# A six-block transformer in one kernel: the second norm and the scan's projections made chunk by chunk inside the first attention's loop, the last attention made chunk by chunk inside the last stage

## Chip, cores and metric

One core of a Trainium2 chip. The metric is device time of the whole kernel in microseconds (us), the median of three runs.

## What is computed

`x` is (32, 64, 128): 32 sequences of 64 rows. The context is (32, 128, 96). Each of six steps adds its result to `x`, with a layer norm ahead of it:

```python
x = x + xattn0(_layernorm(x), ctx)     # 16 heads of 64, keys and values from ctx
x = x + scan(_layernorm(x))            # proj = x @ W_xproj + b; delta = softplus(proj[:, :128])
                                       # h = exp(delta * A) * h + delta * B * x ; y = sum(h * C) + Dp * x
                                       # 16 states; then y @ W_out + b_out
x = x + experts(_layernorm(x))         # 2 of 8 experts, and the normed x itself
x = x + xattn1(_layernorm(x), ctx)     # 16 heads of 8
x = x + attn(_layernorm(x))            # one head, scores triu'd, softmax
x = x + tree_attn(_layernorm(x))       # q, k, v each from a tree of 16 leaf MLPs (hard routing), softmax
```

In the last step the attention is within each sequence of 64 rows and needs q, k and v of that sequence alone. All arithmetic that matters here is in float32; the scan's B and C are split into three bf16 parts whose sum is the float32 value.

## The kernel before

The 2048 rows of `x` lie in SBUF as `T` = 16 tiles of 128 rows, and in `CH` = 4 chunks of `CT` = 4 tiles (512 rows, 8 sequences). Every engine has its own instruction stream, written by hand, and engines meet at semaphores (`S_(name)`). Between stages stands `end_phase` (L263), a barrier: each of the five queues drains and waits for the others. `ps(n)` is PSUM bank n of 8.

**A norm** is made as follows. VectorE collects statistics per tile (`statistics`, L1071), combines them (`moments`, L1088, six small instructions), ScalarE makes a first inverse root (`inverse_std`, L1540), VectorE refines it (`newton`, L1106, four chained instructions) and writes the normed rows to `xn` (`normalise`, L1120); GpSimd does one tile of each chunk (`layernorm`, L433). TensorE turns them (`norm_transposes`, L559) and ScalarE copies them to `xnT` (`copy_rows`, L1547). For norm 0, ahead of the first attention, chunk 0 is made first and chunks 1 to 3 inside the attention's loop at t = 0, 1, 2. Norm 1, ahead of the scan, is made whole after the barrier.

**The first cross attention** (`xattn0`) runs over t = 0 to 16. In iteration t TensorE makes scores of tile t (L635), turns the weights of tile t-1 (L653, banks 4 and 5), makes queries of later tiles (L617), values (L669, banks 4 to 6) and the output projection (L682, bank 7) of tile t-1. VectorE takes maxima (L1164), copies queries (L1156) and half of the turned weights (L1173), makes reciprocals (L1182), copies value sums (L1190), adds to `x` (L1201) and takes its statistics. ScalarE copies the other half (L1587) and does the exponentials (L1577). GpSimd multiplies the weights by the reciprocals in two halves a tile (`normalise0`, L444).

**Ahead of the scan**, after the barrier: norm 1; per chunk a product with `wx` for delta (L821) and one for B and C (L824); on ScalarE the magnitude (L1652), the first bf16 part (L1655), the second (L1648) and the softplus (L1662, L1665); on VectorE the floor of delta (L1351), the rest and its copy (L1359, L1362), the third part (L1344), then delta and delta times x (L1370, L1372). GpSimd adds `bout` to all of `x` (L488). TensorE has fillers (`keep_busy`, products whose result nobody reads).

**The scan** has 64 steps k, 16 states times 4 chunks; the first 32 steps use chunks 0 and 1, the others chunks 2 and 3 (`scan_step`). Step k needs on ScalarE `decay(k)` (L1673) and `copy_b(k)` (L1683), on GpSimd the product with `du` (L502), on VectorE the scan (L1381) and for three steps in four the product with C (L1388); GpSimd does the fourth (L496). TensorE spreads B and C over the partitions (L839, L851) and adds up (L869). `decay` and `copy_b` run a few steps ahead, in one queue in the order of the code.

**The last stage** loops over g2 = 0 to 12, chunk c and q, k or v: `hidden(g2)` (L1020, 16 instructions), the relu on ScalarE (L1761), the masking by leaf on VectorE (L1518), `leaves_out(g2-1)` (L1036 for q and k, L1043 for v), copied by VectorE (L1530, L1532). The masks come by DMA (`spread`, L359). After the loop's last `hidden`, all 32 sequences' scores are made (`own_scores`, L946), VectorE does the softmax in two halves (`softmax`, L1447) beside the last leaf sums, and then TensorE turns the weights (L960), ScalarE copies them (L1743), TensorE makes the values (L968) and VectorE adds (L1483), chunk after chunk, each followed by the output DMA of its chunk (L386).

Of the kernel before, what the change touches and what calls it, by code (L numbers as in the profile page):

```python
# [14 lines left out]
P = 128  # L15
# [12 lines left out]
def build(nc, A, out, leaf_rows):  # L28
# [24 lines left out]
    def own_tiles(k):  # L53

        return CT if k == 0 else CT - 1
# [5 lines left out]
    with ExitStack() as ctx:  # L61
# [33 lines left out]
        pool = sb("pool", [P, 22528])  # L95
# [55 lines left out]
        delta = at(0, (2048,))  # L151
        du = at(2048, (2048,))
# [6 lines left out]
        bcs = at(15360, (2048,), 96, BF16)  # L159
        bcr = [at(16384 + 512 * n, (512,), 32) for n in range(2)]  # L160
        bcm = [at(17408 + 256 * n, (512,), 32, BF16) for n in range(2)]
        tmp = [at(18432 + 512 * n, (512,)) for n in range(4)]
# [27 lines left out]
        eqz = at(12352, (T, S))  # L190
        amx = sb("amx", [P, T])
# [16 lines left out]
        selT = sb("selT", [96, T * P])  # L208
# [25 lines left out]
        def norm_bank(k, c):  # L234

            return (4 if c else 2) if k == 0 else c % 2
# [154 lines left out]
        def _(g):  # L391
# [41 lines left out]
            def layernorm(k):  # L433

                g.wait_ge(S_("ln_r"), k + 2)
# [62 lines left out]
            for k in range(STEPS):  # L498
                n, c = scan_step(k)
                g.wait_ge(S_("sc_bn"), k + 1)  # L500
# [4 lines left out]
            weighted(STEPS - 2)  # L505
            end_phase(g, 1)
# [41 lines left out]
            g.wait_ge(S_("lf_o"), 3 * CH - 1)  # L548
            g.memset(pd, 0.0).then_inc(S_("pd_zero"), 1)  # L549
# [3 lines left out]
        def _(pe):  # L553
# [5 lines left out]
            def norm_transposes(k, chunks=range(CH)):  # L559

                for c in chunks:
# [8 lines left out]
                    tr.then_inc(S_("ln_tr"), 1)  # L570

            def xattn0():
# [68 lines left out]
                def turns(t, g):  # L641
# [4 lines left out]
                    if g < 2:  # L646
                        wait(pe, S_("xa_oev"), 3 * (t - 1) + g + 1)
                        if g == 0:
                            pe.wait_ge(S_("ln_ev"), min(t, CH - 2) + 4)
                    else:  # L650
# [39 lines left out]
                for t in range(T + 1):  # L690
# [13 lines left out]
                    if t < CH - 1:  # L704
                        norm_transposes(0, range(t + 1, t + 2))
# [105 lines left out]

            keep_busy(4, 8)
            norm_transposes(1)
            pe.wait_ge(ld["scan"], 16 * 7)
            pe.wait_ge(S_("ln_ev"), 2 * CH + 2)
            pe.wait_ge(S_("ddp"), 1)
            for c in range(CH):
                xc = xnT[:, CW * c:CW * c + CW]
                if c >= 2:
                    pe.wait_ge(S_("sc_d0"), c - 1)  # L820
                pe.matmul(ps(c % 2), wx[:, 0:D], xc, start=True, stop=True).then_inc(S_("sc_dp"), 1)  # L821
                if c >= 2:
                    pe.wait_ge(S_("sc_r1"), c - 1)
                pe.matmul(ps(2 + c % 2)[0:32, :], wx[:, D:D + 32], xc, start=True, stop=True).then_inc(S_("sc_bc"), 1)  # L824
            keep_busy(4, 14)
            pe.wait_ge(S_("sc_hi"), CH)
            pe.wait_ge(S_("sc_mid2"), CH)
            pe.wait_ge(S_("sc_lo"), CH)
            pe.wait_ge(S_("g1"), 7)
            pe.wait_ge(S_("sc_t"), CH)  # L830
            pe.wait_ge(S_("sc_d0"), CH)

            def spread_b(k):
# [3 lines left out]
                n, c = scan_step(k)  # L837
                wait(pe, S_("sc_bn"), k - 1)
# [20 lines left out]
            def add_up(m):  # L859

                if m < 0:
                    return
                if m % HALF == 0:
                    skip(m // HALF)
# [7 lines left out]
            for k in range(4):  # L872
                spread_b(k)
                if k == 1:
                    keep_busy(4, 10)
            for k in range(STEPS + 4):
                spread_c(k)
# [68 lines left out]
            def own_scores(half):  # L946
# [5 lines left out]
                mm.then_inc(S_("at_sc"), 1)  # L952

# [97 lines left out]
            for g2 in range(3 * CH + 1):  # L1051
# [5 lines left out]
                if g2 == 3 * CH:  # L1057

                    pe.wait_ge(S_("lf_oev"), 3 * CH - 1)
                    pe.wait_ge(S_("lf_h"), NB * 3 * CH)  # L1060
                    own_scores(0)
                    own_scores(1)
                if g2:
                    leaves_out(g2 - 1)
            pe.wait_ge(S_("lf_oev"), 3 * CH)
            attend(1)
# [3 lines left out]
        def _(dve):  # L1070
# [57 lines left out]
            def layernorm(k):  # L1128

                moments(k + 1, slice(0, T), T * (k + 1))  # L1130
                newton(k + 1, slice(0, T))
                dve.wait_ge(S_("ln_r"), k + 2)
                for c in range(CH):
                    normalise(k, c)

            def xattn0():
# [73 lines left out]
                for t in range(T + 1):  # L1210
                    for g in range(4):
                        maximum(t, g)
                    if t == 0:
                        newton(1, slice(CT, T))
                        for c in range(3):
                            output_weights(c)
# [13 lines left out]
                    add(t - 1)  # L1230

# [101 lines left out]
            layernorm(1)  # L1333
            dve.wait_ge(ld["scan"], 16 * 7)
            dve.tensor_scalar(ddp[:], ident[:], dp[:, 0:1], None, ALU.mult).then_inc(S_("ddp"), 1)
            for k in range(2):
                dve.memset(abar(k)[:, 0:CW:S], 0.0).then_inc(S_("sc_zero"), 1)
            dve.wait_ge(S_("ln_ev"), 2 * CH + 2)

            def third(c):  # L1340

# [498 lines left out]
```

## Time and profile before

| | us |
|---|---|
| median of 3 runs | 832.43 (830.26 to 833.3) |
| the profiled execution | 835.41 |
| its span, first to last instruction | 833.7 |

| engine | busy us | share of the span |
|---|---|---|
| TensorE (PE) | 766.0 | 92% |
| VectorE (DVE) | 504.4 | 61% |
| ScalarE (ACT) | 415.9 | 50% |
| GpSimd (POOL) | 318.9 | 38% |

```profile
PE   8889999999877898988897899997889999999997
DVE  5766575665547999996255677776465423323334
ACT  2635364553627788862101999994425224324221
POOL 1356432323331999983603688885010000000000
PEclk9999999999989899999598899999899999999999
```

Each digit is a fortieth of the span, 20.8 us, and tells the busy share in tenths; PEclk is TensorE's granted clock. The first attention fills slices 1 to 11, norm 1 and the projections slices 12 and 13, the scan 14 to 18, the last stage the slices from 30 on. A TensorE product in float32 shows as more than one instruction. A row with "x2" stands for two instructions in a row; the brackets tell how long the engine was idle before, and what released it.

### The profile page before, as it was taken

What the parts mean: (1) busy time and instruction counts of PE and PEld (TensorE: products, weight loads), DVE (VectorE), ACT (ScalarE), POOL (GpSimd) and SP (SyncE); (2) the same over time, 40 slices, a digit from 0 to 9 for tenths busy, and PEclk for the clock granted to TensorE, in tenths of its full rate; (3) what the DMA queues carried; (4) which work ended last, traced back from release to release, by engine and by line L of the source; (5) the groups of instructions that cost most, each with busy time, mean ns of one, the idle gap of its engine ahead of it and who ended that gap; (6) DMA issues with size and microseconds to landing.
All of it is one profiled execution on the core that took longest, in us unless ns stands there. A gap on an engine that the chain in (4) does not pass through costs nothing. (4 is left out here: it accounts for less than half of the span.)

```text
span 833.7 us, 17409 instructions
## 1 busy us (share of the span) xinstructions
PE 766.0 (92%) x6719; PEld 473.0 (57%) x6719; DVE 504.4 (61%) x944; ACT 415.9 (50%) x1434; POOL 318.9 (38%) x245
## 2 busy tenths in 40 slices
PE   8889999999877898988897899997889999999997
PEld 5678888888651333334364566664544464554646
DVE  5766575665547999996255677776465423323334
ACT  2635364553627788862101999994425224324221
POOL 1356432323331999983603688885010000000000
PEclk9999999999989899999598899999899999999999
DMA  7311533120000000001000000000005534233301
GB/s 190 86 26 48 126 100 99 33 72 13 2 1 1 0 0 1 1 1 50 1 1 0 2 3 2 4 3 11 1 1 108 113 72 79 53 69 81 51 1 51
DMA packets 24365, 32.49 MB, mean 39 GB/s; under 512 B 3466, under 2 KB 18554, under 8 KB 24122
## 3 DMA queue, kind: packets, MB, share of 16 engines
q1 hardware_dynamic: 24282, 31.36, 16.1%
q8 instruction: 54, 0.88, 0.4%
q14 instruction: 29, 0.24, 0.1%
HBM read 29.91 MB, written 1.44 MB: 38 GB/s over the span
## 5 line engine op out<-in xcount | busy, mean ns | idle before, releaser
L1761 ACT ACTIVATE pool<-bank,b 128x512 f32<-128x512 f32 x96 | 66.0, 687 | 117.3 <-PE bank L1020 117.3
L448 POOL TENSOR_TENSOR pool<-pool,rs 128x1024 f32<-128x1024 f32 x32 | 60.7, 1897 | 129.2 <-DVE rs L1182 129.2
L1617 ACT ACTIVATE pool<-bank,nmx 128x128 f32<-128x128 f32 x256 | 89.6, 409 | 9.3 <-DVE nmx L1265 7.9
L1577 ACT ACTIVATE pool<-bank,nmx 128x128 f32<-128x128 f32 x256 | 89.8, 422 | 0.1
L502 POOL TENSOR_TENSOR pool<-pool 128x512 f32<-128x512 f32 x64 | 79.3, 1271 | 16.9 <-DVE pool L1372 16.9
L1020 PE MATMUL bank<-xnT,w 128*128 128x512 f32 x192 | 84.9, 593 | 0.0
L1381 DVE TENSOR_TENSOR_SCAN pool<-bank,pool 128x512 f32<-128x512 f32 x64 | 76.2, 1211 | 1.4 <-POOL pool L502 1.4
L549 POOL MEMSET pool<- 128x2048 f32 x1 | 1.8, 1805 | 191.9 <-PE bank L1036 191.9
L465 POOL TENSOR_TENSOR pool<-pool,rs 128x1024 f32<-128x1024 f32 x32 | 60.6, 1896 | 28.9 <-DVE rs L1291 28.5
L1577 ACT ACTIVATION_READ_ACCUMULATOR pool<-bank,nmx 128x1 f32 x256 | 67.3, 263 | 0.0
L869 PE MATMUL bank<-pool,ident 128*128 128x512 f32 x128 | 64.8, 592 | 0.0
L1617 ACT ACTIVATION_READ_ACCUMULATOR pool<-bank,nmx 128x1 f32 x256 | 63.8, 250 | 0.0
L1164 DVE TENSOR_REDUCE nmx<-bank 128x4 f32<-128x512 f32 x64 | 39.7, 683 | 37.5 <-PE bank L635 37.5
L1587 ACT COPY pool<-bank 128x512 f32<-128x512 f32 x32 | 17.2, 589 | 89.0 <-PE bank L653 89.0
L1020 PEld LDWEIGHTS bank<-xnT,w 128*128 128x128 f32 x192 | 36.3, 190 | 43.9 <-issue 43.8
L1036 PE MATMUL bank<-pool,w 128*128 128x512 f32 x128 | 58.7, 613 | 0.0
L1265 DVE TENSOR_REDUCE nmx<-bank 128x4 f32<-128x512 f32 x64 | 42.1, 682 | 25.2 <-PE bank L744 25.2
L1673 ACT ACTIVATE bank<-pool,amin 128x504 f32<-128x504 f32 x64 | 43.8, 685 | 18.5 <-DVE pool L1381 18.0
L682 PE MATMUL bank<-N,pool 128*128 128x128 f32 x384 | 47.1, 280 | 2.7 <-DVE pool L1190 2.7
L635 PE MATMUL bank<-pool 32*128 32x128 f32 x1536 | 48.7, 280 | 0.9 <-DVE pool L1156 0.9
L682 PEld LDWEIGHTS bank<-N,pool 128*128 128x128 f32 x384 | 44.1, 192 | 9.4 <-issue 9.4
L669 PE MATMUL bank<-pool,cx 128*32 128x256 f32 x768 | 44.9, 381 | 3.8 <-DVE pool L1173 3.8
(201 smaller groups left out, 1494.6 us busy)
## 6 DMA issues: line engine op xcount, KB each, us to landing
pool<-in_ctxT SPq DMA_DIRECT2D x32, 192.0 KB, 4.4
pool<-leaf_rows SPq DMA_DIRECT2D x12, 512.0 KB, 9.4
bselb<-leaf_rows SPq DMA_DIRECT2D x12, 512.0 KB, 10.1
cx<-in_ctx SPq DMA_DIRECT2D x8, 192.0 KB, 2.4
ctxT<-in_ctxT SPq DMA_DIRECT2D x1, 1536.0 KB, 10.9
x_sb<-in_x SPq DMA_DIRECT2D x4, 256.0 KB, 9.8
w<-in_q_w SPq DMA_DIRECT2D x2, 512.0 KB, 4.1
w<-in_k_w SPq DMA_DIRECT2D x2, 512.0 KB, 3.8
```

Source lines behind the costliest of these rows:

```text
L448: g.tensor_tensor(own, own, rs[:, t % 2, 8 * half:8 * half + 8, None].broadcast_to([P, 8, KEYS]), ALU.mult).then_inc(S_("xa_norm"), 1)
L465: g.tensor_tensor(own, own, rs1[:, t % 2, 8 * half:8 * half + 8, None].broadcast_to([P, 8, KEYS]), ALU.mult).then_inc(S_("x1_norm"), 1)
L502: g.tensor_tensor(bxs[k % 4], bn[k % 4], du[:, CW * c:CW * c + CW], ALU.mult).then_inc(S_("sc_bx"), 1)
L635: mm = pe.matmul(ps(g)[:, P * (2 * u + s2):P * (2 * u + s2) + P], qm[pair % 2][r, c, 4 * S * b4 + P * s2:4 * S * b4 + P * s2 + P], ctx4[pa ...
L682: mm = pe.matmul(ps(7)[:, 0:P], O2[:, c, s, :], N[:, c, s, :], start=(c == 0 and s == 0), stop=(c == 2 and s == 3))
L869: pe.matmul(ps(4 + m % 2), ident[:], hc[scan_slot(m)], start=False, stop=m % HALF >= HALF - 2).then_inc(S_("sc_acc"), 1)
L1020: pe.matmul(ps(n % 4), w1[:, w, P * k:P * k + P], xnT[:, CW * c:CW * c + CW], start=True, stop=True).then_inc(S_("lf_pre"), 1)
L1036: mm = pe.matmul(o, w2[:, w, k, :], hT[g2 % 2][:, k, :], start=False, stop=(k == NB - 1))
L1381: dve.tensor_tensor_scan(hs[scan_slot(k)], abar(k), bxs[k % 4], 0.0, ALU.mult, ALU.add).then_inc(S_("sc_h"), 1)
L1577: ex = act.activation(prob[t % 2][:, h, :], ps(g)[:, P * j:P * j + P], ACT.Exp, bias=nmx[:, h:h + 1], accum_out=sm[:, t % 2, h:h + 1])
L1617: ex = act.activation(prob1[t % 2][:, h, :], ps(g)[:, P * m:P * m + P], ACT.Exp, bias=nmx1[:, h:h + 1], accum_out=sm1[:, t % 2, h:h + 1])
L1761: act.activation(hT[g2 % 2][:, k, :], ps(n % 4), ACT.Relu, bias=b1[:, w, k:k + 1]).then_inc(S_("lf_h"), 1)
```

## The change

**Norm 1 and the projections move into `xattn0`.** For chunks c = 0 to 2, iterations t = 5+4c to 8+4c carry one step each: 0 moments and inverse root, 1 newton, normalise and transposes, 2 the delta product with magnitude and floor, 3 the B/C product with softplus, delta and the three bf16 parts. Chunk 3 is made inside the scan: its moments ahead of step 0, the rest behind scans 0 to 6. VectorE now does all four tiles of a chunk in norm 1. The transposes and products use bank 4, and the next iteration's first turn (`turns(t-1, 0)`) waits until that bank is free (`free_late`). The tables for the scan (`amin`, `ddp`) are made at t = 4 and 5. Delta, du and the B/C parts get their own places in SBUF, `tmp` two buffers instead of four.

**After the attention's barrier** the scan starts at once: fillers and norm are gone, and eight fillers stand ahead of chunk 3's transposes. GpSimd adds `bout` after the scan's last product, in four parts.

**The last attention is made per chunk.** In the loop of the last stage, at g2 = 3c+3 TensorE makes chunk c's scores (bank 6) ahead of `leaves_out`, VectorE and ScalarE its softmax; at g2 = 3c+4 the turns (bank 7), and behind `leaves_out` the values (bank 6) and VectorE's add. Behind the loop are chunk 3's turns, values and add.

The core of the diff (waits and tables of unchanged kind left out):

```diff
+        def late_work(t):
+            c, step = divmod(t - 5, CH)
+            return (c, step) if t >= 5 and c < 3 else (None, None)
...
@@ gpsimd
-            layernorm(1)
-            g.wait_ge(S_("ln_ev"), 2 * CH + 2)
-            g.wait_ge(ld["scan"], 16 * 7)
-            g.tensor_tensor(x[:], x[:], bout[:, None, :].broadcast_to([P, T, D]), ALU.add).then_inc(S_("x_bias"), 1)
-            g.wait_ge(S_("sc_du"), CH)
...
             weighted(STEPS - 2)
+            for c in range(CH):
+                xc = x[:, CT * c:CT * c + CT, :]
+                g.tensor_tensor(xc, xc, bout[:, None, :].broadcast_to([P, CT, D]), ALU.add).then_inc(S_("x_bias"), 1)
...
@@ tensor
+            def free_late(t):
+                c, step = late_work(t)
+                if step == 1:
+                    pe.wait_ge(S_("ln_ev"), CH + c + 3)
+                elif step == 2:
+                    pe.wait_ge(S_("sc_d0"), c + 1)
+                elif step == 3:
+                    pe.wait_ge(S_("sc_r1"), c + 1)
+            def late(t):
+                c, step = late_work(t)
+                if t < CH - 1:
+                    norm_transposes(0, range(t + 1, t + 2))
+                elif step == 1:
+                    norm_transposes(1, range(c, c + 1))
+                elif step == 2:
+                    project_delta(c, 4)
+                elif step == 3:
+                    project_bc(c, 4)
...
                     project(t - 1)
-                    if t < CH - 1:
-                        norm_transposes(0, range(t + 1, t + 2))
+                    late(t)
...
             for k in range(4):
                 spread_b(k)
-                if k == 1:
-                    keep_busy(4, 10)
+            spread_c(0)
+            spread_c(1)
+            keep_busy(5, 8)
+            pe.wait_ge(S_("sc_r1"), 3)
+            norm_transposes(1, range(3, 4))
+            project_delta(3, 5)
+            project_bc(3, 4)
...
                 if g2:
                     leaves_out(g2 - 1)
+                if g2 >= 3 and step == 1:
+                    final_values(c)
+            final_turns(CH - 1)
+            final_values(CH - 1)
...
@@ vector, xattn0
                     for g in range(4):
                         maximum(t, g)
+                    if step == 0:
+                        chunk_moments(c)
...
                     if t < CH - 1:
                         dve.wait_ge(S_("ln_r"), 2)
                         normalise(0, t + 1)
+                    elif step == 1:
+                        chunk_normalise(c)
                     outputs(t - 1, 0)
                     outputs(t - 1, 1)
                     reciprocals(t, 1)
                     outputs(t - 1, 2)
                     add(t - 1)
...
+                    if step == 2:
+                        delta_floor(c, 4)
+                    elif step == 3:
+                        delta_input(c)
+                        rest_bc(c, 4)
+                        third(c)
@@ vector, scan loop
+                if k == 0:
+                    chunk_normalise(3)
...
+                if k == 1:
+                    delta_floor(3, 5)
+                elif k == 2:
+                    rest_bc(3, 4)
+                elif k == 4:
+                    third(3)
+                elif k == 6:
+                    delta_input(3)
@@ scalar, scan
+            copy_b(0)
             decay(0)
+            chunk_std(3)
+            copy_b(1)
             decay(1)
+            copy_b(2)
+            copy_rows(1, 3)
+            magnitude(3, 5)
+            first(3, 4)
             for k in range(STEPS):
+                if k == 2:
+                    second(3)
+                elif k == 3:
+                    softplus(3)
                 copy_b(k + 3)
```

## Rows read from the trace of the kernel before

**Rows 1.** Windows: each engine's busy us in five stretches, granted clock next

```profile
102.00:200.00 98.00, 97.99 (x1468) 83.62 (x1464) 63.02 (x122) 51.15 (x261) 26.55 (x14) 1.00 0.24 68
247.00:251.00 4.00, 3.33 (x4) 0.69 (x4) 0.45 (x1) 1.59 (x4) 3.34 (x1) 0.50 0.00 0
270.00:277.00 7.00, 2.85 (x7) 1.03 (x8) 6.61 (x7) 4.79 (x9) 7.00 (x7) 0.50 0.00 0
283.00:300.00 17.00, 15.69 (x45) 5.68 (x44) 17.00 (x20) 13.88 (x25) 16.74 (x14) 1.00 0.00 0
700.00:810.00 110.00, 110.00 (x353) 55.33 (x351) 36.94 (x21) 38.49 (x56) 0.00 (x0) 1.00 0.30 57
```

**Rows 2.** Timeline of TensorE in the attention loop: start, us, instruction

```profile
57.90 2.92 PE L682 MATMUL bank<-N,pool 128*128 128x128 f32 x24 [1.40 <-DVE pool L1190]
...
107.99 2.80 PE L669 MATMUL bank<-pool,cx 128*32 128x256 f32 x48
...
113.59 2.96 PE L635 MATMUL bank<-pool 32*128 32x128 f32 x96
```

**Rows 3.** Timeline of VectorE in the attention loop

```profile
54.73 2.42 DVE L1125 TENSOR_SCALAR xn<-x_sb,mean,rstd 128x128 f32<-128x128 f32 x4
...
106.56 1.28 DVE L1173 COPY pool<-bank 128x512 f32<-128x512 f32 x2
...
116.62 2.48 DVE L1164 TENSOR_REDUCE nmx<-bank 128x4 f32<-128x512 f32 x4 [2.30 <-PE bank L635]
```

**Rows 4.** Timeline of GpSimd at t = 2

```profile
54.41 1.90 POOL L448 TENSOR_TENSOR pool<-pool,rs 128x1024 f32<-128x1024 f32 x1 [4.22 <-DVE rs L1182]
```

**Rows 5.** Timeline of VectorE between attention and scan, norm 1

```profile
239.80 0.19 DVE L1094 TENSOR_TENSOR lnv<-st 128x16 f32<-128x16 f32 x1 [0.21 <-SPq L266]
...
240.51 0.18 DVE L1103 SCALAR_TENSOR_TENSOR lnv<-lnv 128x16 f32<-128x16 f32 x1
241.36 0.18 DVE L1111 TENSOR_TENSOR lnv<-rstd 128x16 f32<-128x16 f32 x1 [0.68 <-ACT rstd L1545]
...
242.20 1.68 DVE L1125 TENSOR_SCALAR xn<-x_sb,mean,rstd 128x128 f32<-128x128 f32 x6
```

**Rows 6.** Timeline of TensorE: the last projection, the first and third delta product

```profile
235.98 2.94 PE L682 MATMUL bank<-N,pool 128*128 128x128 f32 x24
...
247.68 2.05 PE L821 MATMUL bank<-xnT,wx 128*128 128x512 f32 x2 [0.72 <-issue]
...
253.48 1.13 PE L821 MATMUL bank<-xnT,wx 128*128 128x512 f32 x2
```

**Rows 7.** Timeline: the first magnitude on ScalarE, the first floor on VectorE

```profile
249.76 0.69 ACT L1652 ACTIVATE pool<-bank,bx 128x512 f32<-128x512 f32 x1 [1.82 <-PE bank L821]
...
250.55 0.75 DVE L1351 TENSOR_SCALAR pool<-bank,bx 128x512 f32<-128x512 f32 x1 [4.17 <-ACT pool L1652]
```

**Rows 8.** Timeline of the scan's start: VectorE's scans 0, 6, 7; GpSimd's products

```profile
270.39 2.44 DVE L1381 TENSOR_TENSOR_SCAN pool<-bank,pool 128x512 f32<-128x512 f32 x2 [1.37 <-POOL pool L502]
...
281.24 1.21 DVE L1381 TENSOR_TENSOR_SCAN pool<-bank,pool 128x512 f32<-128x512 f32 x1
...
282.95 1.22 DVE L1381 TENSOR_TENSOR_SCAN pool<-bank,pool 128x512 f32<-128x512 f32 x1
...
269.10 6.16 POOL L502 TENSOR_TENSOR pool<-pool 128x512 f32<-128x512 f32 x5 [16.93 <-DVE pool L1372]
```

**Rows 9.** Timeline of VectorE and GpSimd ahead of the second cross attention

```profile
443.40 0.19 DVE L1094 TENSOR_TENSOR lnv<-st 128x16 f32<-128x16 f32 x1 [0.58 <-SPq L266]
443.50 1.03 DVE L1095 TENSOR_TENSOR lnv<-st 128x16 f32<-128x16 f32 x1
...
443.45 4.09 POOL L457 TENSOR_TENSOR pool<-pool,gmask 128x512 f32<-128x512 f32 x4 [33.50 <-SPq L266]
```

**Rows 10.** Timeline of the end: scores, turns, values and the last add

```profile
811.18 2.09 PE L950 MATMUL bank<-pool 128*64 128x64 f32 x64 [0.78 <-DVE pool L1530]
...
823.63 1.09 PE L960 MATMUL bank<-ident,pool 128*128 128x128 f32 x8 [0.78 <-DVE pool L1532]
...
824.96 2.05 PE L968 MATMUL bank<-pool 128*128 128x128 f32 x16 [0.24 <-ACT pool L1743]
...
830.21 0.69 DVE L1483 TENSOR_TENSOR x_sb<-bank,x_sb 128x512 f32<-128x512 f32 x1 [0.20 <-PE bank L968]
```

More of the change, by code:

```diff
@@ L158, in build @@
         yT = at(13312, (2048,))
[L159 to L162, printed above, removed]
+        bcs = at(22528, (2048,), 96, BF16)
+        bcr = [at(23552 + 512 * n, (512,), 32) for n in range(2)]
+        bcm = [at(24576 + 256 * n, (512,), 32, BF16) for n in range(2)]
+        tmp = [at(25088 + 512 * n, (512,)) for n in range(2)]
         bselb = sb("bselb", [P, 32, P], BF16)
@@ L810, in _ @@
             end_phase(pe, 2)
[L812 to L815, printed above, removed]
+            pe.wait_ge(S_("g1"), 7)
             pe.wait_ge(S_("ddp"), 1)
[L817 to L831, printed above, removed]
             def spread_b(k):
@@ L1519, in _ @@
                                           ALU.mult).then_inc(S_("lf_m"), 1)
[L1520 to L1523 removed]
+                if g2 >= 3 and g2 % 3 == 0:
+                    final_softmax(g2 // 3 - 1)
                 if g2:
@@ L1552, in layernorm, with chunk_std, magnitude, softplus @@
             def layernorm(k):
-                inverse_std(k + 1, slice(0, T))
+                inverse_std(norm_index(k), slice(0, T))
                 for c in range(CH):
                     copy_rows(k, c)
+            def chunk_std(c):
+                inverse_std(2 + c, slice(CT * c, CT * c + CT))
+            def magnitude(c, b):
+                act.wait_ge(S_("sc_dp"), c + 1)
+                wait(act, S_("sc_delta"), c - 1)
+                act.activation(tmp[c % 2], ps(b), ACT.Abs, bias=bx[:, 0:1]).then_inc(S_("sc_t"), 1)
+            def softplus(c):
+                act.wait_ge(S_("sc_t"), c + 1)
+                act.activation(tmp[c % 2], tmp[c % 2], ACT.Exp, scale=-1.0).then_inc(S_("sc_e"), 1)
+                act.wait_ge(S_("sc_e"), c + 1)
+                act.activation(tmp[c % 2], tmp[c % 2], ACT.Ln, bias=onec[:, 0:1]).then_inc(S_("sc_ln"), 1)
+            def first(c, b):
+                act.wait_ge(S_("sc_bc"), c + 1)
+                act.activation(bcs[0:32, CW * c:CW * c + CW], ps(b)[0:32, :], ACT.Identity,
+                               bias=bbc[:, 0:1]).then_inc(S_("sc_hi"), 1)
+            def second(c):
+                act.wait_ge(S_("sc_r1"), c + 1)
+                if c >= 2:
+                    act.wait_ge(S_("sc_lo"), c - 1)
+                act.copy(bcm[c % 2], bcr[c % 2]).then_inc(S_("sc_mid"), 1)
             def xattn0():
@@ L1602, in xattn0 @@
                         exponentials(t, g)
+                    c, step = late_work(t)
                     if t < CH - 1:
                         copy_rows(0, t + 1)
+                    elif t == 4:
+                        act.wait_ge(ld["scan"], 16 * 7)
+                        act.activation(amin[:], alog[:], ACT.Exp).then_inc(S_("sc_a"), 1)
+                        act.wait_ge(S_("sc_a"), 1)
+                        act.mul(amin[:], amin[:], -1.0).then_inc(S_("sc_a"), 1)
+                    elif step == 0:
+                        chunk_std(c)
+                    elif step == 1:
+                        copy_rows(1, c)
+                    elif step == 2:
+                        magnitude(c, 4)
+                    elif step == 3:
+                        softplus(c)
+                        first(c, 4)
+                        second(c)
             def xattn1():
@@ L1752, in _, with final_exponential, final_copy @@
             layernorm(5)
+            def final_exponential(c):
+                act.wait_ge(S_("at_sub"), c + 3)
+                act.activation(scf, scf, ACT.Exp, scale=D_SCALE).then_inc(S_("at_exp"), 1)
+            def final_copy(c):
+                act.wait_ge(S_("at_pt"), c + 5)
+                wait(act, S_("at_y"), c + 4)
+                act.copy(pdTf, ps(7).rearrange("p (a b) -> p a b", b=P)).then_inc(S_("at_ptev"), 1)
             for c in range(CH):
```

225 lines of the change are left out of this document (136 added, 89 removed).

## The prediction

> **What bounds the kernel now.** I read the busy slices first, then the stages in time. In the first cross attention TensorE is busy 97.99 of 98.00 us, in the last stage 110.00 of 110.00, and in the scan VectorE 17.00 of 17 with GpSimd at 16.74 [rows 1]. So in both loops that take new work, TensorE sets the pace, and what is put into them costs its full TensorE time unless something goes out too. What the change can win is the stretch between attention and scan: the last output projection ends at 238.92 [rows 6], the first scan starts at 270.39 and the eighth (k = 7, from where the change adds nothing more) at 282.95 [rows 8]. That is 44.0 us from projection to eighth scan, against which the new path is summed.
>
> **Part 1a: TensorE work put into the attention loop (+5.9).** Three chunks get four transposes each, eight cost 1.09 [rows 10], so 0.5 a chunk; three `wx` products for delta and three for B/C. At full clock two such products take 1.13 as the row has it with its tail [rows 6], 0.87 when others follow. The last B/C product lies behind the last projection and is counted in 1c. 3 x 0.5 + 5 x 0.87 = 5.9. Nothing hides it.
>
> **Part 1b: VectorE work that TensorE waits for (+12.4).** Three places.
> Moments (t = 5, 9, 13) stand between the maxima and the turned-weight copies. Six instructions run from 239.80 to the last at 240.51 [rows 5], 0.9 in all. The second turned copy ends at 107.84 [rows 3] and the value products start at 107.99 [rows 2]: the slack is 0.15, the price 0.75. At t = 9 and 13 the chunk before it leaves `third` behind: after a projection VectorE has add and statistics (0.65), then two delta steps, the rest, `third` and a wait for a ScalarE copy, each of 512 columns and so 0.6 to 0.75 [rows 7], and a short copy between: 4.25 in all. Its idle gap there is 2.30 [rows 3] after those 0.65, together 2.96, and the B/C product widens it to 3.83, so 0.4 spills over. 0.75 + 2 x 1.15 = 3.05.
> Normalise (t = 6, 10, 14) has a twin in the trace: at t = 2 the first norm does it at the same place. Four normalises took 2.42 [rows 3] where six take 1.68 after the barrier [rows 5], since the first waited until GpSimd's 1.90 us product begun at 54.41 was over [rows 4]; TensorE then stood 1.40 before its projection [rows 2]. The new code has four chained newton steps ahead, 241.36 to 242.20 [rows 5]: the first takes the wait for GpSimd, so 1.05 is added, making 2.45. At t = 14 there is no query copy before it and the wait is whole: 2.65. Sum 7.55. Bounds for it: 4.2 (1.40 each, newton hidden) and 9 (3.0 each, a second wait for GpSimd).
> GPSIMD Engine Reference in the Trainium skill, section Specifications, says that VectorE instructions in a 2-port mode or with two SBUF inputs contend with GpSimd for SBUF. It speaks against this change, as the newton and moment steps have two SBUF inputs. The trace agrees: a 16-column step took 1.03 beside GpSimd, its like 0.19 [rows 9]. Without that rule the normalise term would be some 3.1 instead of 7.55.
> Waits for bank 4: TensorE's `free_late` has scores (2.96) [rows 2] to cover ScalarE and VectorE (0.69 and 0.75 [rows 7], with 0.2 of hand-over) except in iteration 16, which has no scores. There it waits until `sc_d0` of chunk 2: 1.8, nothing beside it. Part 1b is 3.05 + 7.55 + 1.8 = 12.4; the loop thus ends 18.2 later.
> What else sits behind these waits: ScalarE's std, copy, magnitude and softplus follow its exponentials, where it is idle some 6 us; `amin`, `ddp` and the wait for the scan loads (long landed) lie in idle time. GpSimd loses its fourth tile to VectorE, which is in the four above. No DMA is moved.
>
> **Part 1c: from the last projection to the eighth scan (-11.4).** Times from the projection's end. The B/C product ends at 0.9, `third(2)` at 4.3, the barrier at 4.5. `spread_b(0)` 4.95, ScalarE's copy 5.6, GpSimd's product 6.9, scan 0 at 6.95 (before: 31.5). Then chunk 3 comes in. Newton and normalise stand behind scan 0 and ahead of scan 1, while GpSimd works on its 1.25 us products [rows 8]: two waits as in [rows 9], done at 11.4 instead of 10.2. Scan 1 ends at 12.6. ScalarE's queue now holds copy, magnitude and `first(3)` ahead of `decay(2)`, and each waits for TensorE in turn: eight fillers and four transposes to 12.95, copy 13.7, delta product 14.7, magnitude 15.5, floor 16.35, B/C product 17.3, first 18.1, copy_b(3) 18.6, decay(2) 19.25. Scan 2, which needs it, starts at 19.3; VectorE has had one floor since 13.2. From there it works nearly without a gap: scans 2 to 6 (five at 1.21 [rows 8], 6.05), four products, rest, copy, third and two delta steps (5.85 at 0.65 to 0.75, the copy 0.4), 0.7 until decay(4), which ScalarE has behind `second(3)`, and 0.7 of waits for GpSimd's products: 13.3, scan 7 at 32.6. 44.0 - 32.6 = 11.4 saved.
> The clock: sparse work let TensorE run at half clock (granted 0.50, the 1.2 GHz level) at 247 to 251 and 270 to 277 [rows 1]; a product took 2.05 there [rows 6]. I take transposes at the low level and the two products at the high one, as the fillers come before. All high gives scan 7 at 31.2 (12.8 saved), and no SBUF waits 29.7 (14.4); all low gives 34.6 (9.4).
> Later edits: the bias moves behind GpSimd's last product. Four parts of 1.25 start near 373.6 on the old axis, the first is needed at 378.4, the last at 382.9: hidden, with 3 us to spare; were it not, the whole would cost about 4. Scan steps from k = 7 and the wait at k = 32 find their data done.
>
> **Part 2: last attention per chunk (-0.15).** The work is the same: 64 score instructions 2.09, transposes 0.54 and values 1.02 a chunk [rows 10]. For three chunks scores, turns and values (6.2) go ahead of the last leaf sums in a loop without TensorE gaps; behind it one chunk's turns, copy, values and add are left, 6.0 to the end of the span instead of 10.9 (the last add starts at 830.21 [rows 10], the span ends 3.5 later). VectorE's softmax fits between the second masking and the leaf sums' end (2.9 of some 5 us), the exponential and copy on ScalarE likewise. 6.2 less the 1.56 of scores that leave the old place is 4.7 in, 4.85 out. Bounds: -1 (the old stalls of 0.78 gone entirely) and +2 (0.2 for each of nine switches).
>
> **Sum.** 5.9 + 12.4 - 11.4 - 0.15 = +6.7, taken as +6.6. The profiled execution took 835.41 with a span of 833.7, so 840.3 and 842.0; the median shown is 832.43, 3.0 below that execution, and becomes 839.0. Bounds of the terms: 1b from 8.5 to 14, 1c from -14.4 to -9.4, part 2 from -1 to +2: together -1.0 to +12.5.
>
> **Rivals.**
> Covered loop, on the other side (0.10): VectorE is busy only 63 of 98 us in the loop [rows 1], so its new work might move into its gaps and TensorE never wait. Then the loop costs 5.9 + 1.8, and with all at high clock the entry saves 12.8: -5.1, with part 2 827.2. It decides as faster once the waits of 1b are under 1 us in sum. Against it stands the 1.40 of rows 2, at the same place.
> Cold entry (0.20): TensorE stays at its low level throughout chunk 3 and the entry saves 9.4 while VectorE's waits for GpSimd take 1.5 more and part 2's switches 1: +11.1, 843.5. The rows at 0.50 speak for it, the fillers against. TensorE: Matmul & The Clock Gate in the Trainium skill (HAM oscillation) warns that idle gaps drop the clock; by that rule this rival is what the sparse entry gives.
> Half price (0.25): the newton steps slip in before GpSimd starts and VectorE catches up after moments; 1b is 8.5, entry 12.2 saved: +2.1, 834.5, no measurable change.
> Entry held up (0.02): the scan starts no earlier, as chunk 3's chain blocks it; +18 or more. Rows 8's path needs only chunks 0 and 1, against it.
>
> **How the numbers follow.** Forecast 0.43, the others as given. 0.5% is 4.2 us, about what a measurement of this kernel can tell from no change: 828.3 to 836.6. Faster 0.10; same 0.27 (half price and a low tail of the forecast); slower 0.63. The range reaches from 831.0 (the lower bounds together, a little beyond) to 845.0 (cold entry and 1.5).
>
> **What would show it.** TensorE idle about 2.5 before the projection at t = 6 and 10, 0.8 before the values at t = 5; attention's last projection near 257; first scan some 7 us after it and scan 2 some 12 after the first; VectorE's normalises above 1 us in the scan; TensorE without gaps from 650 on. I would be wrong if `free_late` waited in other iterations, if VectorE's steps in the loop were as short as beside an idle GpSimd, or if the tail shrank without the leaf loop growing.

## The result and the profile after

The changed kernel took 845.14 us (median of 4, 842.43 to 848.07) against 832.32 for the one before: a ratio of 1.015 with an interval of 1.0124 to 1.0177. It is slower by 12.8 us where 6.6 was forecast, with its median at the far end of the forecast's range (845.0). The profiled execution took 845.03 with a span of 843.2.

TensorE's timeline in the attention loop, changed kernel:

```profile
94.66 1.13 PE L665 MATMUL bank<-xnT,M 128*128 128x256 f32 x4 [0.28 <-DVE pool L1271]
...
95.94 2.80 PE L718 MATMUL bank<-pool,cx 128*32 128x256 f32 x48 [0.16 <-DVE pool L1288]
...
114.05 4.27 PE L731 MATMUL bank<-N,pool 128*128 128x128 f32 x24 [2.25 <-DVE pool L1305]
...
173.41 4.53 PE L731 MATMUL bank<-N,pool 128*128 128x128 f32 x24 [2.26 <-DVE pool L1305]
...
231.91 2.92 PE L731 MATMUL bank<-N,pool 128*128 128x128 f32 x24 [2.15 <-DVE pool L1305]
...
250.24 1.06 PE L702 MATMUL bank<-ident,pool 128*128 128x128 f32 x8 [1.66 <-DVE pool L1219]
251.63 1.71 PE L702 MATMUL bank<-ident,pool 128*128 128x128 f32 x8 [0.33 <-ACT pool L1743]
254.21 4.99 PE L718 MATMUL bank<-pool,cx 128*32 128x256 f32 x48 [0.87 <-DVE pool L1288]
```

TensorE, which never waited in the stretch of [rows 1], now stands 2.25, 2.26 and 2.15 us before the projections of t = 6, 10 and 14, and 1.66 ahead of the first turns in iteration 16, as forecast in place and nearly in size. What was not forecast stands in the second column: three groups of products behind such waits take 4.27, 4.53 and 4.99 us instead of 2.94 and 2.80 [rows 2, 6]. The windows of the changed kernel show why (granted clock behind the POOL column):

```profile
114.00:120.00 6.00, 5.95 (x64) 5.79 (x68) 1.76 (x5) 0.59 (x1) 1.90 (x1) 0.72 1.03 253
248.00:258.00 10.00, 7.14 (x54) 4.21 (x56) 3.26 (x7) 3.01 (x5) 0.00 (x0) 0.69 0.00 0
700.00:810.00 110.00, 110.00 (x403) 57.89 (x402) 42.02 (x34) 40.06 (x60) 0.00 (x0) 1.00 0.32 64
```

In a loop that ran at 1.00 for 98 us [rows 1], the mean over 114 to 120 is 0.72: part of it at the 1.2 GHz level, right behind 2.25 us without a product. The transfers that run there (DMA share 1.03) are not the reason: a second profile of the same kernel, further down, has them at 1.01 with the clock at 1.00.

VectorE in iteration 6 of the changed kernel:

```profile
110.03 1.53 DVE L1180 TENSOR_TENSOR lnv<-rstd 128x4 f32<-128x4 f32 x1
111.59 0.16 DVE L1182 SCALAR_TENSOR_TENSOR lnv<-lnv 128x4 f32<-128x4 f32 x1
111.79 0.17 DVE L1185 TENSOR_SCALAR lnv<-lnv 128x4 f32<-128x4 f32 x1
111.99 0.16 DVE L1187 TENSOR_TENSOR rstd<-rstd,lnv 128x4 f32<-128x4 f32 x1
112.19 1.12 DVE L1194 TENSOR_SCALAR xn<-x_sb,mean,rstd 128x128 f32<-128x128 f32 x4
```

GpSimd at the same time:

```profile
109.64 1.90 POOL L462 TENSOR_TENSOR pool<-pool,rs 128x1024 f32<-128x1024 f32 x1 [8.93 <-DVE rs L1297]
```

The first newton step, on 4 columns, lasts 1.53 us, until GpSimd's product ends at 111.54. The others take 0.16 or 0.17. The rule of the GPSIMD Engine Reference (Specifications) in the Trainium skill, that VectorE instructions with two SBUF inputs contend with GpSimd, agrees with this row.

VectorE at the scan's entry, changed kernel:

```profile
268.95 1.22 DVE L1473 TENSOR_TENSOR_SCAN pool<-bank,pool 128x512 f32<-128x512 f32 x1 [1.78 <-POOL pool L512]
...
270.39 1.19 DVE L1182 SCALAR_TENSOR_TENSOR lnv<-lnv 128x4 f32<-128x4 f32 x1
...
273.04 1.22 DVE L1473 TENSOR_TENSOR_SCAN pool<-bank,pool 128x512 f32<-128x512 f32 x1
...
279.99 1.23 DVE L1473 TENSOR_TENSOR_SCAN pool<-bank,pool 128x512 f32<-128x512 f32 x1 [2.96 <-ACT bank L1818]
...
291.02 0.69 DVE L1482 TENSOR_TENSOR pool<-bank,pool 128x512 f32<-128x512 f32 x1 [2.53 <-PE bank L905]
...
294.06 1.64 DVE L1249 TENSOR_TENSOR pool<-pool,xnT 128x512 f32<-128x512 f32 x1
295.62 2.33 DVE L1473 TENSOR_TENSOR_SCAN pool<-bank,pool 128x512 f32<-128x512 f32 x2
```

These answer to [rows 8]. The last projection ends at 262.08. Counted from there, the first scan starts at 6.9, scan 2 at 17.9 and scan 7 at 33.5 (forecast 6.95, 19.3 and 32.6; scan 7 of the kernel before 44.0). The last scan starts at 386.33 against 372.54.

The end, changed kernel, TensorE, answers to [rows 10]:

```profile
827.16 0.69 PE L1002 MATMUL bank<-pool 128*64 128x64 f32 x16 [0.78 <-DVE pool L1654]
...
837.26 0.60 PE L1011 MATMUL bank<-ident,pool 128*128 128x128 f32 x4
838.54 1.16 PE L1019 MATMUL bank<-pool 128*128 128x128 f32 x8 [0.67 <-ACT pool L1914]
```

From the last turns to the span's end it is 5.9 us instead of 10.1 (823.63 to 833.7 before). From the first hidden product of the last stage to the end it is 207.1 instead of 208.7.

### The profile page after: what moved, and what is told of

It is laid out like the page before. It is cut to its first block and busy times, and to the rows that moved or that the text cites. A ratio compares the mean times of both kernels' runs of the same rounds, so it can differ in the third digit from the quotient of the medians.

```text
span 843.2 us, 17444 instructions
## 1 busy us (share of the span) xinstructions
PE 763.3 (91%) x6695; PEld 471.8 (56%) x6695; DVE 516.9 (61%) x990; ACT 417.6 (50%) x1442; POOL 315.8 (37%) x244
## 5 line engine op out<-in xcount | busy, mean ns | idle before, releaser
L1789 ACT ACTIVATE pool<-bank,nmx 128x128 f32<-128x128 f32 x256 | 89.6, 410 | 8.4 <-DVE nmx L1394 6.7
L731 PE MATMUL bank<-N,pool 128*128 128x128 f32 x384 | 49.9, 290 | 9.4 <-DVE pool L1305 9.4
L731 PEld LDWEIGHTS bank<-N,pool 128*128 128x128 f32 x384 | 46.9, 202 | 16.2 <-issue 16.2
L718 PE MATMUL bank<-pool,cx 128*32 128x256 f32 x768 | 47.1, 394 | 4.2 <-DVE pool L1288 4.2
L665 PE MATMUL bank<-xnT,M 128*128 128x256 f32 x192 | 47.4, 383 | 3.0 <-DVE N L1261 1.3
L683 PEld LDWEIGHTS bank<-pool 32*128 32x128 f32 x1536 | 45.7, 192 | 6.1 <-issue 5.5
## 6 DMA issues: line engine op xcount, KB each, us to landing
x_sb<-in_x SPq DMA_DIRECT2D x4, 256.0 KB, 10.1
```

The lines of the kernel that those rows point to most:

```text
L683: mm = pe.matmul(ps(g)[:, P * (2 * u + s2):P * (2 * u + s2) + P], qm[pair % 2][r, c, 4 * S * b4 + P * s2:4 * S * b4 + P * s2 + P], ctx4[pa ...
L731: mm = pe.matmul(ps(7)[:, 0:P], O2[:, c, s, :], N[:, c, s, :], start=(c == 0 and s == 0), stop=(c == 2 and s == 3))
L1789: ex = act.activation(prob1[t % 2][:, h, :], ps(g)[:, P * m:P * m + P], ACT.Exp, bias=nmx1[:, h:h + 1], accum_out=sm1[:, t % 2, h:h + 1])
```

## The experiments

In the table "loop" runs from the start of the fourth projection (t = 4, ahead of all new work) to the start of the last one, and "entry" from the end of the last projection to scan 7; both come from the one profiled execution, the medians from 6 to 12 executions, 4 for the changed kernel. Each ratio is to the executions of the kernel before in the same batch, whose medians were 832.32 to 832.85, so it is not quite the quotient of two numbers in the column beside it.

| kernel | median us | ratio to before, interval | loop | entry |
|---|---|---|---|---|
| before | 832.32 | 1 | 151.56 | 44.0 |
| changed | 845.14 | 1.0124 to 1.0177 | 174.23 | 33.5 |
| changed, again | 842.54 | 1.0086 to 1.0165 | 169.90 | 35.1 |
| part 1 alone | 843.64 | 1.0092 to 1.0182 | 169.87 | 35.2 |
| part 2 alone | 834.60 | 0.9992 to 1.0043 | | |
| fillers in the waits | 838.92 | 1.0037 to 1.0092 | 169.54 | 35.1 |
| normalise early | 835.74 | 1.0007 to 1.0063 | 163.18 | 34.2 |
| normalise late | 836.79 | 1.0010 to 1.0065 | 164.00 | 33.4 |
| bank 0 | 840.74 | 1.0052 to 1.0115 | 168.20 | 33.8 |
| entry's order | 839.47 | 1.0035 to 1.0091 | 169.74 | 33.0 |
| late + bank 0 | 831.54 | 0.9953 to 1.0005 | 159.66 | 34.4 |
| late + bank 0 + order | 828.06 | 0.9909 to 0.9962 | 159.63 | 32.1 |
| the same, norm 3 later | 833.81 | 0.9978 to 1.0042 | 159.68 | 35.9 |

**Which part costs.** Two kernels, each with one part of the change undone (here what is undone for part 1 alone; the other is its mirror).

```diff
-                if g2 >= 3 and step == 0:
-                    final_scores(c)
-                elif g2 >= 3 and step == 1:
-                    final_turns(c)
+                if g2 == 3 * CH:
...
+                    own_scores(0)
+                    own_scores(1)
```

> The changed kernel with its second half undone: norm 1 and the projections stay in the attention's loop, the last attention is whole again behind the last stage. Theory (all of the loss is made between attention and scan, the last attention is neutral): 845 us, ratio to the kernel before 1.015, and from the last hidden product on the trace is that of before. Rival (the per-chunk last attention costs some of the 12.8 us): 840 or less.

> The kernel before with the second half of the change alone (the last attention per chunk). Theory: work moved within a full TensorE, so nothing or a little won: 831.7 us, ratio 0.999 (0.996 to 1.002). Rival (nine more hand-overs in the leaf loop cost): 835, with gaps of TensorE between 650 and the end.

843.64 and 834.60: the loss is part 1's. Part 2 costs between -0.7 and +3.6 us by its interval, which can't be told from nothing; in the profiles the last stage takes 208.3 us with it and 208.7 without.

**Is it the clock?** TensorE gets something to do in the waits: eight ones-products before the projections of t = 6, 10 and 14, six in iteration 16.

```diff
                     pe.wait_ge(S_("xa_qev"), min(3 * T, 3 * t + 12))
+                    if late_work(t + 1)[1] == 1:
+                        keep_busy(7, 8)
```

> The changed kernel with fillers for TensorE (products that nobody reads, bank 7) in its four long waits of the attention loop: eight ahead of the projection in iterations 6, 10 and 14, six ahead of the first turn in iteration 16. The waits stay as long as they are. Theory (the granted clock falls in those waits, and the work behind them pays): the projections at t = 6 and 10 come back from 4.3 and 4.5 to 2.94 us, the values at t = 16 from 5.0 to 2.8, granted clock 1.00 throughout the loop, the loop ends 5 to 6 us sooner, 840 us. Rival (those instructions are slow for another reason, such as the transfers at 114 to 120 us, share 1.03): they stay long, 845 us or more.

TensorE's timeline in this kernel:

```profile
111.55 1.90 PE L571 MATMUL bank<-ones 128*128 128x512 bf16 x8
113.78 2.94 PE L736 MATMUL bank<-N,pool 128*128 128x128 f32 x24 [0.33 <-DVE pool L1310]
...
238.25 4.48 PE L721 MATMUL bank<-pool,cx 128*32 128x256 f32 x48 [1.42 <-DVE pool L1293]
...
251.55 2.80 PE L721 MATMUL bank<-pool,cx 128*32 128x256 f32 x48 [0.98 <-DVE pool L1293]
```

The projection comes no sooner (113.78), as VectorE still lets it wait, but runs at full clock, and so do the values of iteration 16. The median is 838.9 against 842.5 and 845.1. Once, in iteration 15, the clock fell all the same, behind a wait of 1.42 that the kernel before has too, and so the loop of this profile (169.54) is no shorter than that of the changed kernel's second one (169.90). The gain of 3.6 to 6.2 us stands in the medians alone. Part of the loss is clock; the kernel stays slower than the one before, as the waits themselves are still there.

**What makes VectorE late?** The newton steps and the normalise are moved, to before the first reciprocals, which start GpSimd's product, or to the end of the iteration before.

```diff
+                    if step == 1:
+                        chunk_normalise(c)
                     reciprocals(t, 0)
```

```diff
-                    if step == 2:
+                    if step == 0:
+                        chunk_normalise(c)
+                    elif step == 2:
                         delta_floor(c, 4)
```

> The changed kernel with newton and normalise placed ahead of the reciprocals of iteration t, so that GpSimd's 1.9 us product has not yet begun when they run; the same instructions on the same queue. Theory (VectorE's instruction waits until GpSimd's product is over, 1.5 of the 2.25 us): no newton instruction above 0.3 us, TensorE waits about 1.0 us (1.96 of work less 0.9 of slack) at its projection at t = 6, 10 and 14, 3.6 us less, and with the clock held some 3 more: 839 us. Rival (the place in VectorE's order sets it, not GpSimd): waits of 2.2 us as before, 845 us.

> VectorE's newton steps and normalise of a chunk stand at the end of iteration 5, 9 and 13, after that iteration's values are divided, and no longer ahead of the outputs that the next projection reads. My theory (TensorE's waits of 2.2 us before the projections of t = 6, 10 and 14, and the clock that falls in them, come from where the normalise stands): these three waits are gone or below 0.3 us, the projections take 2.94 us again, the attention loop ends 8 to 10 us sooner than in the changed kernel, and the time is 835 to 837, like that of the kernel with the normalise ahead of the reciprocals. The rival (VectorE has no spare time anywhere in the iteration, and what is taken from one wait shows as another): the wait comes back before the turns or the projection of t = 5, 9 and 13, 1 us or more each, and the time is 841 or above.

VectorE, then TensorE, in iteration 6 with the normalise early:

```profile
107.03 0.15 DVE L1180 TENSOR_TENSOR lnv<-rstd 128x4 f32<-128x4 f32 x1
...
107.82 1.11 DVE L1194 TENSOR_SCALAR xn<-x_sb,mean,rstd 128x128 f32<-128x128 f32 x4
```

```profile
110.34 2.92 PE L731 MATMUL bank<-N,pool 128*128 128x128 f32 x24 [0.88 <-DVE pool L1305]
```

GpSimd's product starts only at 109.12 here. With GpSimd idle the step takes 0.15 instead of 1.53, and the waits at t = 6 and 10 fall from 2.25 to 0.88: 1.4 us of each was GpSimd's product, the rest VectorE's own work. The third wait, at t = 14, is gone altogether. With the normalise late the rest is gone too:

```profile
110.31 2.94 PE L731 MATMUL bank<-N,pool 128*128 128x128 f32 x24
```

VectorE had the room: in the kernel before it stands idle 2.30 there [rows 3]. With the late normalise the loop takes 164.00, no less than with the early one, since here the values of iteration 16 ran at the low clock (4.74). The two medians, 835.74 and 836.79, can't be told apart. The late one lies where its theory put it (835 to 837), the early one 3 us below its theory's 839, and both well under the rivals' 845 and 841.

**The wait in iteration 16.** The third chunk's products go to bank 0, which is free after the last exponentials, so `free_late` needn't wait for the floor.

```diff
-                elif step == 2:
-                    project_delta(c, 4)
+                elif step == 2:
+                    if c == 2:
+                        pe.wait_ge(S_("xa_exp"), 4 * T)
+                    project_delta(c, 0 if c == 2 else 4)
```

> The delta and B/C products of the third chunk go to bank 0 in iterations 15 and 16, so that the turns of iteration 16 don't wait for the floor that empties bank 4. My theory: TensorE's wait of 1.66 us before the second group of turns is gone and the values of that iteration take 2.80 us instead of 4.99; the last projection comes 2 to 4 us sooner, and the time is 841 to 843. The rival (the clock falls there for another reason, the load of the iterations before it): the wait is gone but the values or the projection still run at the lower clock, and the gain is 1.7 us at most, 843.5. If VectorE's floor then holds the maxima of iteration 16, the wait shows before the values instead and nothing is gained.

TensorE's timeline in this kernel:

```profile
248.16 1.04 PE L704 MATMUL bank<-ident,pool 128*128 128x128 f32 x8
249.67 1.11 PE L704 MATMUL bank<-ident,pool 128*128 128x128 f32 x8 [0.47 <-ACT pool L1745]
251.77 2.80 PE L720 MATMUL bank<-pool,cx 128*32 128x256 f32 x48 [0.98 <-DVE pool L1290]
```

The wait of 1.66 is gone, the values take 2.80, and the loop is 1.7 shorter than the 169.9 of three other profiles: the wait's length. The low clock at that place is no fixed part of the loss: the values there took 4.99 and 4.74 us in two profiles with the wait, and 2.80 behind the same wait in the changed kernel's second one, below. The median is 840.74 against 842.54 and 845.14; the intervals overlap, so whether more than the 1.7 was won stays open.

**The order at the entry.** ScalarE makes copies and decays of steps 2 and 3 ahead of the last chunk's magnitude and first; VectorE takes floor, rest and third one step later.

```diff
             copy_b(2)
+            copy_b(3)
+            decay(2)
             copy_rows(1, 3)
+            decay(3)
             magnitude(3, 5)
```

> At the scan's entry ScalarE makes the copies of B and the decays of steps 2 and 3 ahead of the last chunk's magnitude and first, and VectorE takes that chunk's floor, rest and third one step later. My theory (the scan's entry is held by ScalarE's order: scan 2 waits 2.96 us for the copy of B that stands behind the last chunk's softplus work): scan 2 starts 3 to 5 us sooner after the first scan (7 to 8 us instead of 11), scan 7 ends up 3 to 4 us sooner, and the time is 841 to 842. The rival (the time goes to the next in the line, TensorE's skip and delta product at the lower clock, or VectorE's own work for the last chunk, which is the same in sum): scan 2 comes sooner, but scan 7 stays at 26 to 27 us after the first, and the time is 844 to 846.

VectorE's scan 2 in this kernel (the first starts at 263.88):

```profile
270.72 1.21 DVE L1473 TENSOR_TENSOR_SCAN pool<-bank,pool 128x512 f32<-128x512 f32 x1
```

Scan 2 starts 6.8 us behind the first instead of 11.0, but scan 7 26.3 instead of 26.7. Of the 4.2 won at scan 2, 0.4 is left: the last chunk's steps that VectorE had done while it waited now stand between the later scans. Against the changed kernel's second profile (12.8 and 28.4) 2.1 of 6.0 is left. So most of the gain at scan 2 is lost again, as the rival said, but not its time of 844 to 846. Of the median's 5.7 the loop's clock has a large share, as the profile that it is set against lost 4.5 us to it (174.23 against 169.74 with the same code).

**The changed kernel again, and the order priced in company.**

> The changed kernel itself, once more. Of three kernels with the same attention loop the traces show different clocks in it: from the end of the fourth projection to that of the last 174.23 us in the changed kernel's profile, 169.87 and 169.74 in those with the change's other part undone and with the other order at the scan's entry. My theory (how far the clock falls in the waits of 2.2 us differs from one execution to the next, up to 4.5 us): the waits of 2.25, 2.26, 2.16 and 1.66 us stand where they stood, but the loop takes 170 to 174 us, and the median lies between 840 and 845. The rival (the loss of 174.23 is this kernel's own and constant): 174 us again and a median of 845.

TensorE's timeline, changed kernel, second profile:

```profile
114.29 2.92 PE L731 MATMUL bank<-N,pool 128*128 128x128 f32 x24 [2.25 <-DVE pool L1305]
...
172.01 2.92 PE L731 MATMUL bank<-N,pool 128*128 128x128 f32 x24 [2.25 <-DVE pool L1305]
...
228.90 4.54 PE L731 MATMUL bank<-N,pool 128*128 128x128 f32 x24 [2.16 <-DVE pool L1305]
...
248.86 1.06 PE L702 MATMUL bank<-ident,pool 128*128 128x128 f32 x8 [1.66 <-DVE pool L1219]
...
252.35 2.80 PE L718 MATMUL bank<-pool,cx 128*32 128x256 f32 x48 [0.98 <-DVE pool L1288]
```

The granted clock over the same 6 us as before:

```profile
114.00:120.00 6.00, 5.71 (x112) 5.57 (x116) 2.00 (x6) 0.59 (x1) 1.90 (x1) 1.00 1.01 283
```

The waits stand where they stood, to 0.01 us, but only the third is followed by a slow projection (4.54). Three profiles of this loop (169.74, 169.87, 169.90) agree, and the first lost 4.3 us more, all of it clock.

> The normalise at the end of its iteration and the third chunk's products in bank 0, but ScalarE's and VectorE's order at the scan's entry as in the changed kernel. Against the kernel with all three edits it gives the price of that order alone. My theory since the last runs (that order brings scan 2 forward but not scan 7, so it is worth 0.4 to 1 us; VectorE's sum of work there is the bound): 828.5 to 829.5, scan 7 some 26 to 27 us behind the first, the last projection at the same distance from the fourth as with all three edits (159.63 us). The rival (it is worth what the times of the single edit seem to say, 845.14 against 839.47): 832 to 834.

> The three edits together: the normalise at the end of its iteration, the third chunk's products in bank 0, the last chunk's ScalarE work behind the copies and decays of steps 2 and 3. My theory (the three are separate waits, each with its own clock loss, and add up): 8 to 10, 2 to 4 and 3 to 4 us, from 845 to 828 to 831, at or below the kernel before. The rival (behind them TensorE's added work and its low clock at the entry hold the time): 834 to 837, no better than the moved normalise alone.

The three edits together take the loop to 159.6 and the median to 828.06, as expected, and below the kernel before: the ratio is 0.9935 (0.9909 to 0.9962), some 5 us. Without the order it is 831.54. By the two ratios (0.9979 and 0.9935, whose intervals just overlap) the order is worth some 3.7, nearer to the rival than to my 0.4 to 1. The traces don't show that much. The entry is 2.3 shorter and the scan behind it 1.1, but the single edit has the same order, and its profile has an entry 0.9 longer than this one and a scan behind it as long as without the order (90.7). What differs between those two is TensorE's clock when it begins to add up: the first four products took 3.62 us in the single edit's profile and 1.88 in this one (a row below). So of the 3.4, some 2 is clock, and the order itself shows 0.4 to 2.1.

**What bounds the entry.** The same kernel, with the last chunk's newton and normalise behind the third scan.

```diff
-                if k == 0:
+                if k == 2:
                     chunk_normalise(3)
```

(floor and rest one step later too)

> All three edits, and the last chunk's newton steps and normalise stand behind the third scan instead of the first, where GpSimd has made its first four products and stands idle. One theory (the two newton steps of 1.19 us are waits for GpSimd's products, 0.16 us of work each, and VectorE is the bound of the entry): the steps take 0.16 us, scan 7 comes 1 to 2 us sooner behind the first, and the time is 826 to 827. The rival (TensorE's chain for the last chunk, transposes, delta product and B/C product one behind the other, is the bound, and it now starts 1 to 1.5 us later): scan 7 comes 0 to 1.5 us later, 828 to 829.5.

VectorE at the entry of this kernel, then one row of ScalarE and one of TensorE:

```profile
258.47 0.16 DVE L1184 SCALAR_TENSOR_TENSOR lnv<-lnv 128x4 f32<-128x4 f32 x1
258.67 0.17 DVE L1187 TENSOR_SCALAR lnv<-lnv 128x4 f32<-128x4 f32 x1
...
267.84 1.22 DVE L1475 TENSOR_TENSOR_SCAN pool<-bank,pool 128x512 f32<-128x512 f32 x1 [3.90 <-ACT bank L1820]
...
277.09 0.69 DVE L1484 TENSOR_TENSOR pool<-bank,pool 128x512 f32<-128x512 f32 x1 [3.79 <-PE bank L907]
```

```profile
270.32 0.62 ACT L1714 CAST pool<-pool 32x512 bf16<-32x512 f32 x1 [2.57 <-DVE pool L1233]
```

```profile
271.87 3.62 PE L893 MATMUL bank<-xnT,ddp 128*128 128x512 f32 x4
```

VectorE and TensorE at the entry with the three edits, for comparison:

```profile
256.14 1.19 DVE L1184 SCALAR_TENSOR_TENSOR lnv<-lnv 128x4 f32<-128x4 f32 x1
257.36 1.20 DVE L1187 TENSOR_SCALAR lnv<-lnv 128x4 f32<-128x4 f32 x1
```

```profile
269.98 1.88 PE L893 MATMUL bank<-xnT,ddp 128*128 128x512 f32 x4
```

The newton steps shrink from 1.19 and 1.20 to 0.16 and 0.17, as GpSimd has stopped, but 833.81 is worse by 5.7 and scan 7 comes 3.8 later. Scan 4 is not late: in spite of its wait of 3.90 it starts 13.8 us behind the first scan, where it is 14.1 with the three edits. The loss comes behind it. `rest` now stands behind scan 4, ScalarE's queue is idle 2.57 until it is done, and `decay(5)` behind that makes scan 5 come 1.6 later. Then VectorE's product with C of step 4 waits 3.79 for TensorE's sums, 0.48 with the three edits: they start later, and they run at the low clock (3.62 against 1.88), which makes the other 2.2. So less work and fewer waits on VectorE did not help; the place of `rest` in the chain through VectorE, ScalarE and TensorE cost more, and a part is clock. The run moves newton and `rest` together, so what newton's place alone is worth stays open. The first theory had the wrong sign, the rival the right one, with too small a size and another link of the chain.

## Why the forecast was right in direction and half the size

The direction was right, and by the forecast's reason: VectorE's new work lies where TensorE waits for it. The size was too small by about half. Step by step, from the second profile of the changed kernel, where the loop grew by 18.3:

- **Part 1a, TensorE's work (5.9).** With the waits edited away, the time from one projection to the next grows by 0.43 for a chunk's transposes and 0.86 for a product: 3 x 0.43 + 5 x 0.86 = 5.6. Right.
- **Part 1b, moments (3.05): over-sized.** TensorE waits 0.28 + 0.16 at t = 5, not 0.75; the spacing grew by 0.52 there, and at t = 9 and 13 by 0.90 above the product's share, 2.3 in all.
- **Part 1b, normalise (7.55).** The three waits are 6.66, the spacings grew by 6.9; place and cause were right, and the moved normalise shows the cause.
- **Part 1b, free_late (1.8).** 1.66, gone with bank 0.
- **The step that failed in the loop** is the sum's silence on the clock: it priced each wait at its own length, in a loop said to stay at full clock. 5.6 + 2.3 + 6.9 + 1.7 = 16.5; the rest up to 18.3 is, but for 0.2, the projection at t = 14, 1.6 slower. In the first profile the same waits cost 4.3 more, 22.7 in all. That the loop "ends 18.2 later" thus holds in three profiles of four by luck: terms that were too large by 1.8 in sum cancel a clock term that was missing. In the fourth it misses by 4.4. I had weighed the clock only at the entry (the cold entry), not in the loop.
- **Part 1c, the entry (-11.4): over-sized.** Saved were 10.5 (33.5) and 8.9 (35.1). First scan and scan 2 were nearly right (6.9 and 17.9; 6.6 and 19.4 in the second profile). TensorE's sums, late and at the low clock, then held VectorE's product with C of step 4 for 2.53, and the delta step beside GpSimd took 1.64, not 0.7. "From k = 7 nothing more" failed as well: from scan 7 to the last it is 90.7 against 89.6, with small waits at 304 to 306 (0.35 for TensorE, 0.51 for GpSimd). That these follow from the sums' late start is not shown by an edit, but the one profile in which they began at the full clock has 89.6 again. Together the saving is 7.8 to 9.4.
- **Bias.** GpSimd's four parts start at 387.40, the first is needed at 392.15: hidden.
- **Part 2 (-0.15).** By the ratio it costs 1.4, with an interval of -0.7 to 3.6: no more than the measurement can tell. The shorter tail and the fuller leaf loop both came.

Added up, part 1 costs 22.7 - 9.4 = 13.3 in the first profile and 18.3 - 7.8 = 10.5 in the second, where the medians say 12.8 and 10.1. Of the first median's miss of 6.2, 4.4 is thus the loop's clock and 2 the entry; of the second's 3.5, the entry has nearly all. (The two profiled spans are only 9.5 and 6.5 above that of the kernel before, whose profiled execution took 2.6 longer in the stages between scan and last stage, where the code is the same, and 1.6 to 2.2 longer in the last.) The covered loop is out, since TensorE did wait; half price is out by size. The cold entry named the right kind of loss at the wrong place: the entry's low clock cost 1 to 2.5 by my estimate (1.3 is 3.16 against 1.88 for the first sums, and the two profiles' entries differ by another 1.5), the loop's 1.6 to 6. TensorE: Matmul & The Clock Gate in the Trainium skill (A second HAM failure mode: psum-queue depth-cycling) tells of a kernel in which brief idles between groups of products came often enough to set the clock swinging between its two levels. The first profile agrees, with 0.72 granted behind a wait of 2.25 us; the second shows 1.00 behind the same wait.

## What to carry to other kernels

Work that is put on a side engine should stand in that engine's idle gap, not just ahead of what the busy engine needs: the same instructions cost TensorE 2.2 us a time in one place and nothing 7.6 us earlier. Price a new wait of TensorE in a full loop at its length and, as a range, at its length plus what the next products cost at half clock (here 1.3 to 2.2 us a time). When one step at an entry is brought forward, look for the serial chain through all engines that every queue stands behind, and don't delay a link of it. One profile of a kernel is one draw of the clock: before two traces are compared, compare the stages whose code is the same.

## What the runs showed of the hardware

A VectorE step of 4 columns that meets a GpSimd product takes as long as what is left of that product: 1.53, 1.19 and 1.20 us where it takes 0.15 to 0.17 beside an idle GpSimd. Scans that read a bank and SBUF took 1.21 to 1.23 in both cases. The clock after an equal wait, at the same place of the same program, fell in one execution and not in the next: behind the waits of 2.25 us at t = 6 the projection took 4.27 and 2.92. The changed kernel's ten executions spread over 839.6 to 848.2. How much of that is this is open, as the kernel before, without these waits, spread over 829.1 to 839.0.
